# Expert stage: the row words copied by ScalarE, and the next rows' high and low parts made before the second activation and product

## The chip, the cores and the metric

The kernel runs on one core of one Trainium2 chip. The metric is the device time of one execution in microseconds (us), taken as the median of several runs. Beside the runs there is one profiled execution, with a trace of every instruction on every engine; times inside it are counted from the start of its span.

## The reference

The reference is one decoder layer on x of shape (16, 128, 256): gated cross attention, then a gated mixture of experts. Only the second half is touched here:

```python
confidences = sigmoid(einsum('bsh,eh->bse', x, conf_w) + conf_b)
bids = confidences * wealth
top_bids, selected_experts = top_k(bids, 2)
routing_weights = softmax(top_bids)
...
def ffn(gw, uw, dw):                 # one of 8 experts, 256 -> 1024 -> 256
    g = einsum('bsh,ih->bsi', x, gw)
    u = einsum('bsh,ih->bsi', x, uw)
    return einsum('bsi,hi->bsh', silu(g) * u, dw)
output = sum over the 2 chosen experts of routing weight * ffn(x)
x = x + tanh(g_ffn[0]) * output
```

Everything is float32. The kernel computes the expert products in three passes of a rounded format: each operand is split into a high part (the rounded value) and a low part (the value less the high part), and high by high, high by low and low by high are summed.

## The kernel before

**Two stages.** The first stage does attention and routing and scatters each normalised row, with two extra words behind its 256 values (its weight and its token number), into the region of each chosen expert in a table in HBM, `expert_rows`. The second stage, the expert stage, loops over 8 experts, and within an expert over blocks of 128 rows. How many blocks an expert has is read from `ctrl` at run time. In this case there are 38 blocks: experts 0, 1, 3, 5 and 6 have one, expert 2 has two, expert 4 has fifteen and expert 7 sixteen.

**A block on TensorE** (`tensor`, `body`). There is no planner: each engine has its own loop over the same blocks, the order on each engine is the order of the program text, and semaphores tie them. For block n TensorE waits until the rows' high and low parts are there (`x_ok`), then issues: the first half of gate and up (`gate_up(0)`, 12 matmuls), the transposes of the previous block's second product (`act_transposed(1)`, 4), the first half of the down projection of the previous block (`down(0)`, 8 matmuls), the second half of gate and up (`gate_up(1)`, 12), the transposes of the next block's rows (`x_transposed(n + 1)`, 2), the transposes of this block's first product (`act_transposed(0)`, 4), and the second half of the down projection of the previous block (`down(1)`, 8). The first `down(0)` that uses a new expert's down weights stands in the block after that expert's first one, and it waits until both pieces of these weights are split (`dn_split`).

**What ScalarE and VectorE do in a block.** ScalarE (`scalar`) applies silu to each half (`gate`), rounds the transposed product to its high part `a_hi` (`a_part`), rounds the next rows to `x_hi` (`x_part`), and scales half of the output (`y`). VectorE (`vector`) multiplies silu by the up half into `act_s` (`times_up`), subtracts to get the low parts `a_lo` (`a_rest`) and `x_lo` (`x_rest`, which raises `x_ok`), and adds the output into `y_ring` (`y`). `x_rest` also copies the two words per row, `xb[:, DM:ROW]`, into a slot of the ring `meta`, whose address is in a register; SyncE loads the next rows into `xb` once that copy and the transposes are done (`load`).

**What the first block of an expert does besides.** `in_first()` marks it. There the weights of the next expert's gate and up are split: ScalarE rounds four pieces of 128 by 1024 to `w_hi` (L112), VectorE subtracts to get four pieces of `w_lo` (L116), two before `times_up(n, 0)` and two after `a_rest(1, ...)`. The down weights of this expert are split in two pieces: ScalarE rounds one ahead of `gate(n, 1)` and one behind `a_part(0, ...)` (L112), and GpSimd (`gpsimd`) subtracts to get the low halves in `w_dn` (L116), then goes on to `scatter(n)`: it copies ids and rows of a finished block and issues the indirect DMA that adds them to `out`.

Of the kernel before, what the change touches and what calls it, by code (L numbers as in the profile page):

```python
# [13 lines left out]
B, S, DM, H = 16, 128, 256, 8  # L14
# [9 lines left out]
ROW = DM + 2  # L24
# [4 lines left out]
YRING, META = 4, 8  # L29
# [6 lines left out]
ALU, ACT = mybir.AluOpType, mybir.ActivationFunctionType  # L36
# [943 lines left out]
def phase_b(nc, b_ctx, g):  # L980
# [15 lines left out]
    meta, silu, a_hi, a_lo = (early[n] for n in ("meta", "silu", "a_hi", "a_lo"))  # L996
    xb = sb("xb", [P, ROW])
# [23 lines left out]
    def over_blocks(eng, body, before=None):  # L1021

        g = eng.alloc_register(f"block_{eng.engine.value}")
        eng.reg_mov(g, 0)
        first = eng.alloc_register(f"first_{eng.engine.value}")

        def in_first():
            return eng.If_ne(first, 0)

        def blocks(e, slot, has_next):
            eng.reg_mov(first, 1)
            if before:
                before(e)
            n = eng.value_load(ctrl[0:1, bass.ds(e, 1)], min_val=1, max_val=T // P)
            with eng.Fori(0, n) as j:
                body(eng.snap(g, min_val=0, max_val=2 * T // P + E), slot, e, j, has_next, in_first)  # L1040
                eng.reg_mov(first, 0)
                eng.reg_add(g, g, 1)

        with eng.Fori(0, E // 2 - 1) as pair:
            for slot in range(2):
                blocks(2 * pair + slot, slot, (True, True))
        for slot in range(2):
            blocks(E - 2 + slot, slot, (slot == 0, False))
        return g

    def pairs_before(e, slot):

        return (e - slot) // 2

    def count(eng, g):
        return eng.snap(g, min_val=E, max_val=2 * T // P + E)
# [110 lines left out]
    def ring(eng, name, size, start):  # L1167

        r = eng.alloc_register(name)
        eng.reg_mov(r, start)  # L1170

        def turn():
            eng.reg_add(r, r, 1)
            eng.reg_alu(r, r, size - 1, ALU.bitwise_and)

        return (lambda: eng.snap(r, min_val=0, max_val=size - 1)), turn

    def scalar(act):
        at, turn = ring(act, "meta_act", META, META - 1)

        def x_part(n):
            act.wait_ge(xt_ps, n + 2)
            act.activation(x_hi[:, :, :].rearrange("p k s -> p (k s)"), ps_x[:, 0:DM], ACT.Copy).then_inc(x_hi_ok, 1)

        def gate(n, c):
            act.wait_ge(gu_ps, 2 * n + c + 1)
            act.activation(silu[c][:, :], ps_g[c][:, :], ACT.Silu).then_inc(silu_ok, 1)  # L1187

        def a_part(c, at_count):
            act.wait_ge(at_ps, at_count)  # L1190
            act.activation(a_hi[c][:, :, :].rearrange("p k s -> p (k s)"), ps_t[c][:, :], ACT.Copy).then_inc(a_hi_ok, 1)  # L1191

        def y(n):
            act.wait_ge(yb_ps, n + 1)
            w = meta[:, bass.ds(at(), 1), 0:1].rearrange("p a b -> p (a b)")
            act.activation(y_part[:, :], ps_y2[:, DM:2 * DM], ACT.Copy, scale=w).then_inc(part_ok, 1)
            turn()

        act.wait_ge(init_ok, 1)
        act.activation(silu[0][:, :], act_s[1][:, :], ACT.Silu).then_inc(silu_ok, 1)  # L1200
        act.wait_ge(ctrl_ok, 1)
        x_part(0)

        def round_gu(e, slot, pieces):
            act.wait_ge(gu_ld[slot], 16 * (pairs_before(e, slot) + 1))
            for i in pieces:
                round_piece(act, gu_piece(slot, i), gu_hi)

        def round_dn(e, slot, pieces):
            act.wait_ge(dn_ld[slot], 16 * (pairs_before(e, slot) + 1))  # L1210
            for i in pieces:
                round_piece(act, dn_piece(slot, i), dn_hi)

        def body(n, slot, e, j, has_next, in_first):
            if has_next[0]:
                with in_first():
                    act.wait_ge(left_a, 1)
                    round_gu(e + 1, 1 - slot, range(GU_PIECES // 2))
            gate(n, 0)
            a_part(1, 2 * n + 1)  # L1220
            with in_first():
                if has_next[0]:
                    round_gu(e + 1, 1 - slot, range(GU_PIECES // 2, GU_PIECES))
                round_dn(e, slot, range(DN_PIECES // 2))
                if has_next[0]:
                    act.wait_ge(dn_split, DN_PIECES * e + 1)
                    load_dn(act, e + 1, 1 - slot)
            gate(n, 1)
            x_part(n + 1)
            a_part(0, 2 * n + 2)  # L1230
            with in_first():
                round_dn(e, slot, range(DN_PIECES // 2, DN_PIECES))
            y(n)

        g = over_blocks(act, body)
        n = count(act, g)
        a_part(1, 2 * n + 1)
        y(n)

    def vector(dve):  # L1240
        at, turn = ring(dve, "meta_dve", META, META - 1)
        to, turn_to = ring(dve, "meta_to", META, 0)
        y_at, turn_y = ring(dve, "y_dve", YRING, YRING - 1)
        zero = sem("zero")
        dve.sem_inc(meta_ok, 1)
        dve.tensor_copy(meta[:, META - 1, 1:2], pad_id[:, :]).then_inc(zero, 1)
        fill = [meta[:, :, 0], act_s[1][:, :], a_hi[0][:, :, :].bitcast(F32), a_lo[0][:, :, :].bitcast(F32)]
        for ap in fill:
            dve.memset(ap, 0.0).then_inc(zero, 1)
        dve.wait_ge(zero, len(fill) + 1)  # L1250
        for s in (act_ok, a_ok, yb_ok, init_ok):
            dve.sem_inc(s, 1)

        def x_rest(n):
            dve.wait_ge(x_hi_ok, n + 1)
            dve.tensor_copy(meta[:, bass.ds(to(), 1), :].rearrange("p a b -> p (a b)"), xb[:, DM:ROW]).then_inc(meta_ok, 1)
            turn_to()
            dve.tensor_tensor(x_lo[:, :, :].rearrange("p k s -> p (k s)"), ps_x[:, 0:DM],  # L1258
                              x_hi[:, :, :].rearrange("p k s -> p (k s)").bitcast(F32), ALU.subtract).then_inc(x_ok, 1)

        def times_up(n, c):
            dve.wait_ge(silu_ok, 2 * n + c + 2)
            dve.tensor_tensor(act_s[c][:, :], silu[c][:, :], ps_u[c][:, :], ALU.mult).then_inc(act_ok, 1)  # L1263

        def a_rest(c, a_count):
            dve.wait_ge(a_hi_ok, a_count)
            dve.tensor_tensor(a_lo[c][:, :, :].rearrange("p k s -> p (k s)"), ps_t[c][:, :],  # L1267
                              a_hi[c][:, :, :].rearrange("p k s -> p (k s)").bitcast(F32), ALU.subtract).then_inc(a_ok, 1)

        def y(n):  # L1270
            dve.wait_ge(part_ok, n + 1)
            dve.wait_ge(y_copied, n + 1)
            w = meta[:, bass.ds(at(), 1), 0:1].rearrange("p a b -> p (a b)")
            dve.scalar_tensor_tensor(y_ring[:, bass.ds(y_at(), 1), :].rearrange("p a b -> p (a b)"), ps_y2[:, 0:DM], w,  # L1274
                                     y_part[:, :], ALU.mult, ALU.add).then_inc(yb_ok, 1)
            turn()
            turn_y()

        x_rest(0)

        def rest_of_gu(e, slot, pieces):
            for i in pieces:
                dve.wait_ge(gu_hi, GU_PIECES * e + i + 1)
                rest_of_piece(dve, gu_piece(slot, i), gu_split)

        def body(n, slot, e, j, has_next, in_first):
            if has_next[0]:
                with in_first():
                    rest_of_gu(e + 1, 1 - slot, range(GU_PIECES // 2))
            times_up(n, 0)  # L1290
            a_rest(1, 2 * n + 1)
            if has_next[0]:
                with in_first():
                    rest_of_gu(e + 1, 1 - slot, range(GU_PIECES // 2, GU_PIECES))
            times_up(n, 1)
            x_rest(n + 1)
            a_rest(0, 2 * n + 2)
            y(n)

        g = over_blocks(dve, body)  # L1300
        n = count(dve, g)
        a_rest(1, 2 * n + 1)
        y(n)

    def gpsimd(pool):
# [42 lines left out]
        pool.nop(nofuse=True)  # L1348

    return {"sync": sync, "tensor": tensor, "scalar": scalar, "vector": vector, "gpsimd": gpsimd}  # L1350


# [42 lines left out]
```

## Time and profile before

| | |
|---|---|
| median of 3 runs | 555.74 us (555.51 to 556.62) |
| the profiled execution, its own time | 556.19 us |
| its span, first to last instruction | 554.5 us |
| TensorE matmul busy | 501.8 us, 90% of the span |
| VectorE busy | 287.6 us, 52% |
| ScalarE busy | 249.2 us, 45% |
| GpSimd busy | 208.8 us, 38% |
| mean granted TensorE clock | 0.969 of full speed |

The span is the time between the first and the last instruction of the trace; about 1.7 us of the execution lie outside it. Busy shares are means over both stages. The expert stage begins at about 161 us of the span. In the rows, PE is TensorE's matmuls, PEld its weight loads, DVE is VectorE, ACT ScalarE, POOL GpSimd. A row of the timeline gives start, duration, engine, line, operation, the tile written, the tiles read and their shape, how many such instructions are merged, and in brackets how long the engine had been idle before and what ended that.

### The profile page before, as it was taken

Reading aid. Unit: us, or ns where it says so; the run is one execution under the profiler, and the core shown is the slowest. Engines: PE = TensorE matmul, PEld = TensorE weight load, DVE = VectorE, ACT = ScalarE, POOL = GpSimd, SP = SyncE. Lnnn points to the kernel's source line nnn. Section 1 sums busy time; section 2 is a strip of 40 time slices with the busy share of each in tenths; the row PEclk is TensorE's granted clock in tenths of the full one; section 3 lists DMA queues with packets and bytes.
Section 4 is the critical chain, followed back from the end, with each engine's and each line's share of the span. In section 5 each row is a group of like instructions: output and inputs, shape, how many; then the busy total and the mean of one; then the engine's idle time right before and its main releaser. Section 6 shows DMA issues by size and latency. Waiting matters only on the chain.

```text
span 554.5 us, 12014 instructions
## 1 busy us (share of the span) xinstructions
PE 501.8 (90%) x3223; PEld 419.0 (76%) x3224; DVE 287.6 (52%) x708; ACT 249.2 (45%) x660; POOL 208.8 (38%) x238
## 2 busy tenths in 40 slices
PE   4999999999329998999999999989999999999990
PEld 3888888887217777788888888877888888888870
DVE  2768888877716848643333333387333434333330
ACT  1577767777227847532323323276332323232320
POOL 6323556533635757713131212258522121313121
PEclk9999999999759999999999999999999999999996
DMA  8662322111258967411112121553211121111211
GB/s 264 214 219 95 98 83 63 58 50 59 96 143 321 313 219 230 138 29 26 22 28 28 29 28 29 134 161 105 30 29 28 29 28 29 26 23 27 28 19 19
DMA packets 27004, 49.86 MB, mean 90 GB/s; under 512 B 3297, under 2 KB 23905, under 8 KB 24929
## 3 DMA queue, kind: packets, MB, share of 16 engines
q1 hardware_dynamic: 17968, 32.18, 17.5%
q0 software_dynamic: 7296, 9.47, 10.0%
q10 hardware_dynamic: 1712, 7.88, 4.4%
q8 instruction: 13, 0.21, 0.2%
q14 instruction: 15, 0.11, 0.1%
HBM read 36.76 MB, written 12.75 MB: 89 GB/s over the span
## 4 chain that ended last, share of the span: by engine, by line
PE 82%; issue 6%; DMA 3%; DVE 3%; POOL 2%; ACT 1%; SPq 0%; DVEq 0%; POOLq 0%; ACTq 0%
PE ps_g L1110 20%; PE ps_u L1110 19%; PE ps_y L1126 12%; PE ps_t L1116 5%; PE ps_y L1125 5%; PE bank L574 3%; PE bank L583 2%; PE bank L606 2%; PE bank L634 2%; PE bank L565 2%; PE ps_s L599 2%; POOL expert_rows L408 2%; PE ps_x L1100 1%; PE ps_s L591 1%; DMA w_rest_s<-in_w_rest 1%
## 5 line engine op out<-in xcount | busy, mean ns | idle before, releaser
L1263 DVE TENSOR_TENSOR act_s<-silu,ps_u 128x512 f32<-128x512 f32 x76 | 52.2, 687 | 176.7 <-ACT silu L1187 176.7
L1187 ACT ACTIVATE silu<-ps_g 128x512 f32<-128x512 f32 x76 | 45.4, 598 | 190.5 <-PE ps_u L1110 190.5
L1126 PE MATMUL ps_y<-w_dn,a_hi 128*128 (+1 forms) x312 | 117.8, 405 | 1.0 <-DVE y_ring L1274 1.0
L1327 POOL CAST ids<-meta 128x1 int32 x39 | 10.2, 261 | 200.5 <-DVE y_ring L1274 191.2
L1125 PE MATMUL ps_y<-w_dn,a_lo 128*128 (+1 forms) x273 | 79.7, 292 | 0.0
L1311 POOL DMA_INDIRECT out<-y_out,ids x40 | 64.4, 1609 | 30.7 <-POOL y_out L1328 30.4
L1110 PE MATMUL ps_g<-w_hi,x_hi 128*128 128x512 f32 x152 | 62.4, 411 | 7.9 <-DVE x_lo L1258 7.9
L1126 PEld LDWEIGHTS ps_y<-w_dn,a_hi 128*128 128x128 f32 x312 | 58.8, 189 | 9.7 <-DVE y_ring L1274 1.2
L1110 PE MATMUL ps_u<-w_hi,x_hi 128*128 128x512 f32 x152 | 60.8, 400 | 0.0
L1110 PE MATMUL ps_u<-w_lo,x_hi 128*128 128x512 f32 x152 | 60.7, 399 | 0.0
L1110 PE MATMUL ps_g<-w_hi,x_lo 128*128 128x512 f32 x152 | 60.6, 398 | 0.0
L1110 PE MATMUL ps_g<-w_lo,x_hi 128*128 128x512 f32 x152 | 60.4, 397 | 0.0
L1110 PE MATMUL ps_u<-w_hi,x_lo 128*128 128x512 f32 x152 | 60.2, 396 | 0.0
L1125 PEld LDWEIGHTS ps_y<-w_dn,a_lo 128*128 128x128 f32 x273 | 51.4, 188 | 1.8
L1267 DVE TENSOR_TENSOR a_lo<-ps_t,a_hi 128x512 fp32r<-128x512 f32 x77 | 52.5, 682 | 0.1
L116 POOL TENSOR_TENSOR w_dn<-raw,w_dn 128x1024 fp32r<-128x1024 f32 x16 | 42.8, 2687 | 23.3 <-ACT w_dn L112 23.3
L460 ACT ACTIVATE pr<-ps_s,ntop 128x128 f32<-128x128 f32 x128 | 45.2, 375 | 2.8 <-DVE ntop L733 2.8
L1191 ACT ACTIVATE a_hi<-ps_t 128x512 fp32r<-128x512 f32 x77 | 46.1, 599 | 0.0
L1116 PE MATMUL ps_t<-ident,act_s 128*128 128x128 f32 x308 | 46.1, 272 | 0.0
L1116 PEld LDWEIGHTS ps_t<-ident,act_s 128*128 128x128 f32 x308 | 37.2, 141 | 5.3
L1110 PEld LDWEIGHTS ps_g<-w_hi,x_hi 128*128 128x128 f32 x152 | 28.7, 189 | 16.3 <-DVE x_lo L1258 10.5
L116 DVE TENSOR_TENSOR w_lo<-raw,w_hi 128x1024 fp32r<-128x1024 f32 x28 | 34.3, 1267 | 7.4 <-ACT w_hi L112 7.3
(155 smaller groups left out, 913.2 us busy)
## 6 DMA issues: line engine op xcount, KB each, us to landing
raw<-in_w_experts SPq DMA_DIRECT2D x8, 2048.0 KB, 8.6
raw<-in_w_experts ACTq DMA_DIRECT2D x7, 1024.0 KB, 5.1
xb<-expert_rows SPq DMA_DIRECT2D x39, 129.0 KB, 2.0
x_all<-in_x SPq DMA_DIRECT2D x16, 128.0 KB, 4.3
out<-x SPq DMA_DIRECT2D x16, 128.0 KB, 1.7
ctx_s<-in_ctx_t SPq DMA_DIRECT2D x15, 128.0 KB, 2.6
expert_rows<-pad_rows SPq DMA_DIRECT2D x8, 129.0 KB, 2.3
mask_s<-in_mask SPq DMA_DIRECT2D x8, 128.0 KB, 2.2
```

Source lines behind the costliest of these rows:

```text
L116: eng.tensor_tensor(lo, src, hi.bitcast(F32), ALU.subtract).then_inc(done, 1)
L460: ins = act.activation(pr[:, b % 2, h, :], ps_s[:, j, m * S:(m + 1) * S], ACT.Exp, bias=ntop[:, b % 2, h:h + 1], accum_out=rsum[:, b % 2, ...
L574: ins = pe.matmul(ps_v, ctx_s[:, b % LD_RING, kk, :], wv_s[:, kk, :], start=(kk == 0), stop=(kk == KD - 1))
L1110: ins = pe.matmul(bank[:, :], x_part[:, kk, :], w_part[:, at:at + CH], start=(i == 0), stop=(i == len(passes) - 1))
L1116: ins = pe.transpose(ps_t[c][:, n * P:(n + 1) * P], act_s[c][:, n * P:(n + 1) * P], ident[:, :])
L1125: pe.matmul(ps_y2[:, 0:DM], a_lo[c][:, n, :], w[:, 0:DM], start=False, stop=False)
L1126: ins = pe.matmul(ps_y2[:, :], a_hi[c][:, n, :], w, start=(k == 0), stop=(k == KI - 1))
L1187: act.activation(silu[c][:, :], ps_g[c][:, :], ACT.Silu).then_inc(silu_ok, 1)
L1191: act.activation(a_hi[c][:, :, :].rearrange("p k s -> p (k s)"), ps_t[c][:, :], ACT.Copy).then_inc(a_hi_ok, 1)
L1263: dve.tensor_tensor(act_s[c][:, :], silu[c][:, :], ps_u[c][:, :], ALU.mult).then_inc(act_ok, 1)
L1267: dve.tensor_tensor(a_lo[c][:, :, :].rearrange("p k s -> p (k s)"), ps_t[c][:, :], a_hi[c][:, :, :].rearrange("p k s -> p (k s)").bitcast( ...
L1311: pool.indirect_dma_start(out[:, :], bass.IndirectOffsetOnAxis(ap=ids[:, 0:1].bitcast(U32), axis=0), y_out[:, :], None, compute_op=ALU.add ...
```

## The change

The copy of the two words per row moves from VectorE (in `x_rest`) to ScalarE (in `x_part`, behind the rounding of `x_hi`), with its ring register. On ScalarE `x_part(n + 1)` moves ahead of `gate(n, 1)`, and on VectorE `x_rest(n + 1)` moves ahead of `times_up(n, 1)`. ScalarE's `y` gets one more wait, on the copies that ScalarE itself has made.

```diff
     def scalar(act):
         at, turn = ring(act, "meta_act", META, META - 1)
+        to, turn_to = ring(act, "meta_to", META, 0)
 
         def x_part(n):
             act.wait_ge(xt_ps, n + 2)
             act.activation(x_hi[:, :, :].rearrange("p k s -> p (k s)"), ps_x[:, 0:DM], ACT.Copy).then_inc(x_hi_ok, 1)
+            act.activation(meta[:, bass.ds(to(), 1), :].rearrange("p a b -> p (a b)"), xb[:, DM:ROW], ACT.Copy)\
+               .then_inc(meta_ok, 1)
+            turn_to()
...
         def y(n):
             act.wait_ge(yb_ps, n + 1)
+            act.wait_ge(meta_ok, n + 1)
...
+            x_part(n + 1)
             gate(n, 1)
-            x_part(n + 1)
             a_part(0, 2 * n + 2)
...
     def vector(dve):
         at, turn = ring(dve, "meta_dve", META, META - 1)
-        to, turn_to = ring(dve, "meta_to", META, 0)
...
         def x_rest(n):
             dve.wait_ge(x_hi_ok, n + 1)
-            dve.tensor_copy(meta[:, bass.ds(to(), 1), :].rearrange("p a b -> p (a b)"), xb[:, DM:ROW]).then_inc(meta_ok, 1)
-            turn_to()
             dve.tensor_tensor(x_lo[:, :, :].rearrange("p k s -> p (k s)"), ps_x[:, 0:DM],
                               x_hi[:, :, :].rearrange("p k s -> p (k s)").bitcast(F32), ALU.subtract).then_inc(x_ok, 1)
...
+            x_rest(n + 1)
             times_up(n, 1)
-            x_rest(n + 1)
             a_rest(0, 2 * n + 2)
             y(n)
```

## Rows read from the trace of the kernel before

**Rows 1.** TensorE's waits, 160 to 555 us: total us, times, longest.
```profile
PE ps_g L1110 <- DVE x_lo L1258: 7.9, 8, 1.7
```

**Rows 2.** Stretch of expert 4's blocks: length, busy of each engine, clock, DMA, GB/s.
```profile
232.00:362.00 130.00, 130.00 (x686) 108.59 (x684) 47.36 (x97) 40.27 (x83) 28.84 (x40) 1.00 0.22 43
```

**Rows 3.** Timeline, start of the expert stage, TensorE.
```profile
163.46 0.79 PE L1110 MATMUL ps_g<-w_hi,x_hi 128*128 128x512 f32 x1 [1.31 <-DVE x_lo L1258]
```

**Rows 4.** The tile meta: ns min/median/max, first and last start.
```profile
L1256 DVE COPY meta<-xb x39: 160/163/1751, 162.8 to 535.6; 128x2 f32 x39
```

**Rows 5.** Timeline around the end of expert 3's one block.
```profile
213.40 2.36 DVE L116 TENSOR_TENSOR w_lo<-raw,w_hi 128x1024 fp32r<-128x1024 f32 x2
...
214.48 0.38 PE L1100 MATMUL ps_x<-ident,xb 128*128 128x128 f32 x2
214.58 5.77 POOL L116 TENSOR_TENSOR w_dn<-raw,w_dn 128x1024 fp32r<-128x1024 f32 x2 [1.99 <-ACT w_dn L112]
...
214.67 0.60 ACT L1187 ACTIVATE silu<-ps_g 128x512 f32<-128x512 f32 x1 [0.18 <-PE ps_u L1110]
...
215.17 0.38 ACT L1183 ACTIVATE x_hi<-ps_x 128x256 fp32r<-128x256 f32 x1
...
215.43 0.61 ACT L1191 ACTIVATE a_hi<-ps_t 128x512 fp32r<-128x512 f32 x1
...
215.67 0.68 DVE L1263 TENSOR_TENSOR act_s<-silu,ps_u 128x512 f32<-128x512 f32 x1
...
215.91 1.07 ACT L112 ACTIVATE w_dn<-raw 128x1024 fp32r<-128x1024 f32 x1
...
216.27 1.75 DVE L1256 COPY meta<-xb 128x2 f32 x1
216.31 0.39 PE L1126 MATMUL ps_y<-w_dn,a_hi 128*128 x1
...
217.93 0.41 DVE L1258 TENSOR_TENSOR x_lo<-ps_x,x_hi 128x256 fp32r<-128x256 f32 x1
...
218.39 0.51 PE L1110 MATMUL ps_g<-w_hi,x_hi 128*128 128x512 f32 x1 [1.70 <-DVE x_lo L1258]
...
218.74 0.39 PE L1110 MATMUL ps_g<-w_lo,x_hi 128*128 128x512 f32 x1
...
219.65 2.92 DVE L116 TENSOR_TENSOR w_lo<-raw,w_hi 128x1024 fp32r<-128x1024 f32 x2 [0.32 <-ACT w_hi L112]
...
221.66 0.48 PE L1126 MATMUL ps_y<-w_dn,a_hi 128*128 x1
```

**Rows 6.** Timeline, expert 4's down weights and their first use.
```profile
225.53 2.76 POOL L116 TENSOR_TENSOR w_dn<-raw,w_dn 128x1024 fp32r<-128x1024 f32 x1 [0.36 <-ACT w_dn L112]
...
228.55 2.40 POOL L116 TENSOR_TENSOR w_dn<-raw,w_dn 128x1024 fp32r<-128x1024 f32 x1 [0.26 <-ACT w_dn L112]
...
231.96 0.48 PE L1126 MATMUL ps_y<-w_dn,a_hi 128*128 x1
```

**Rows 7.** Timeline, expert 2's down weights and their first use.
```profile
193.74 5.58 POOL L116 TENSOR_TENSOR w_dn<-raw,w_dn 128x1024 fp32r<-128x1024 f32 x2 [2.20 <-ACT w_dn L112]
...
200.64 0.48 PE L1126 MATMUL ps_y<-w_dn,a_hi 128*128 x1
```

**Rows 8.** Timeline, expert 7's second piece of down weights and its first use.
```profile
393.93 2.40 POOL L116 TENSOR_TENSOR w_dn<-raw,w_dn 128x1024 fp32r<-128x1024 f32 x1 [2.53 <-ACT w_dn L112]
...
396.59 0.50 PE L1126 MATMUL ps_y<-w_dn,a_hi 128*128 x1
```

**Rows 9.** Timeline, the end of a later block of expert 7.
```profile
449.99 0.42 DVE L1258 TENSOR_TENSOR x_lo<-ps_x,x_hi 128x256 fp32r<-128x256 f32 x1
...
450.32 0.39 PE L1126 MATMUL ps_y<-w_dn,a_hi 128*128 x1
...
450.80 0.40 PE L1110 MATMUL ps_g<-w_lo,x_hi 128*128 128x512 f32 x1
```

**Rows 10.** A small ScalarE instruction of the first stage: ns min/median/max.
```profile
L490 ACT ACTIVATE ratio<-gap x5: 194/196/204, 100.0 to 147.7; 128x2 f32<-128x2 f32 x5
```

## The prediction, made before the change was run

> **What bounds the kernel now.** I read TensorE's waits first, then the busy time by stretch, then the timeline around the waits. The change lies in the expert stage, and there TensorE sets the end: in the long run of expert 4's blocks it is busy for all of 130 us at full clock (granted clock 1.00, the 2.4 GHz level) [rows 2]. So only what makes TensorE wait in this stage can be won. It waits for `x_lo` eight times, 7.9 us together [rows 1]. One of these is the start of the stage, 1.31 us [rows 3], which is a true chain: rows, transposes, `x_hi`, `x_lo`. The other seven, 6.6 us, all end the first block of an expert (experts 0 to 6), or rather hold up the block behind it.
>
> The reader should see two things in the timeline of expert 3 [rows 5]. `x_hi` is ready at 215.55, yet `x_lo` starts at 217.93. VectorE first multiplies (215.67) and then spends 1.75 us on a copy of 128 by 2 words, which by its median takes 0.16 us [rows 4]. That copy ends at 218.02, when GpSimd is through with the first of its two `w_dn` pieces: both together run from 214.58 to 220.35, one alone takes 2.40 [rows 6], so the first ends at about 217.95. The copy waits for GpSimd's instruction. Second, the wait costs more than its entry: from the last matmul of `down(1)` (216.31) to the second of `gate_up(0)` (218.74) are 2.43 us, and two steps of 0.23 would be 0.47, so 1.96 us are lost where the row shows 1.70. With about 0.26 more for each of the seven, 8.4 us are lost there.
>
> **Part one: the copy leaves VectorE.** What goes is 0.16 us in a quiet block and up to 1.75 in an expert's first block [rows 4]. `x_lo` reads one operand from PSUM; like the multiply at 215.67 (0.68 us while GpSimd works [rows 5]) it does not stretch. On ScalarE the copy is not in the trace; the nearest row is an activation of the same 128 by 2 words, 0.20 us [rows 10], against 0.38 for `x_hi`. From start to start activations here lie about 0.11 us closer than their durations (0.60 gives 0.50, 0.38 gives 0.26 [rows 5]), so I take 0.1 us of ScalarE's time; bounds 0 and, if the register address costs as much as the slowest VectorE copy, 1.75.
>
> The Trainium skill (SBUF — State Buffer, § Who interferes with whom) says that VectorE and GpSimd share a pair of ports as an exclusive lock: a VectorE copy within SBUF takes it, an instruction with one SBUF input does not, and ScalarE never waits for anyone. The trace agrees for the copy (1.75 against 0.16 us); by the rule ScalarE's copy would cost its 0.2 us whatever GpSimd does.
>
> **Part two: the new order.** In expert 3's block the transposes end at 214.86, so `x_hi` runs from 214.90, the copy from 215.16, silu from about 215.3 (now 214.67), `a_hi` from 215.8, and the second `w_dn` rounding from 216.3 (now 215.91): 0.4 us later. VectorE is busy with `w_lo` until it can start the next instruction at 215.67; that is now `x_lo`, done at 216.1. TensorE wants it at 216.54. The wait disappears with some 0.4 us to spare. The multiply ends at about 216.7; TensorE's transposes of it come only behind the 12 matmuls of `gate_up(0)`, from first matmul to `down(0)` 3.27 us (218.39 to 221.66). That later silu and multiply therefore cost nothing; without that cover they would cost 0.6 us a block. SyncE's load of the next rows and ScalarE's extra wait in `y` cost nothing: the words are copied earlier than before, and `y` waits for a copy that its own engine has already made.
>
> **What is late next.** With 1.96 us gone, `down(0)` behind expert 3 would start at 221.66 − 1.96 = 219.70. It needs both `w_dn` pieces, and GpSimd ends the second at 220.35. Nothing in the change makes GpSimd faster. Its first piece started while VectorE's second `w_lo` of the pair was running, which ends at 215.76, and then needs 2.2 us more; the second follows at once, and ScalarE's rounding for it, late by 0.4, ends at 217.4, before GpSimd is free at 217.95. So `down(0)` starts at about 220.45 (0.1 us for the signal; the nearest row is `x_lo`'s end at 218.34 to the matmul at 218.39), and of 1.96 us only 1.2 come out.
>
> Expert 4 follows at once. VectorE's next `w_lo` pair is held until GpSimd ends at 220.35 (2.92 us where an undisturbed pair takes 2.36 [rows 5]), and it is held as long after the change; GpSimd's rows and DMA come behind that pair, so its next first piece still ends near 228.29 and the second, no longer waiting for ScalarE, at about 230.65 instead of 230.95 [rows 6]. `down(0)` starts at 230.75 instead of 231.96: again 1.2 us in all, not 1.2 more. The gain is one slack of GpSimd per run of short experts, not one per expert. Experts 5 and 6 repeat the pattern of 3 and 4 (slacks 1.3 and 1.0): 1.2 us. Experts 0, 1 and 2 end with `w_dn` done at 199.32 and `down(0)` at 200.64, slack 1.32 [rows 7]; carried through the three blocks with the same durations GpSimd ends between 199.1 and 199.3, so 1.3 us, which includes the 0.16 us that the first copy saves at the start.
>
> Expert 7: the slack is 396.59 − 396.33 = 0.26 us [rows 8], and there GpSimd waits for ScalarE, which is 0.3 later plus the signal: 0.1 us lost. Quiet blocks: `x_lo` ends at 450.41, TensorE goes from 450.32 to 450.80, 0.48 us against 0.47 [rows 9]. That is 0.01 us for each of some 30 blocks, 0.3 us, bounds 0 and 0.6.
>
> **The sum.** 1.3 + 1.2 + 1.2 − 0.1 + 0.3 = 3.9 us. The profiled execution took 556.19 us, span 554.5 and 1.7 around it; it would take 552.3. It lies 0.45 above the median, so the median goes from 555.74 to 551.8.
>
> **Rivals.**
>
> *All of the waits come out.* If GpSimd's pieces move forward with TensorE, 8.4 + 0.16 + 0.3 give about 8.8 us: 546.9. For it: GpSimd idles 2 us before its first piece in experts 2 and 3 [rows 5, 7]. Against it: that idle time ends with ScalarE's rounding, whose start does not move within the block.
>
> *The order of the two engines turns.* In expert 3 GpSimd's first piece starts at 214.58, and VectorE's second `w_lo` of the pair 213.40 to 215.76 starts at about 214.57. A few hundredths earlier and GpSimd would go first; `w_lo` would wait some 2.3 us, end at about 218.1, and `x_lo` at 218.5, as late as now. In experts 3 and 5 that takes back 1.2 us each, in the chain of experts 0 to 2 about 1.3. One or two of these leave 1.4 to 2.7 us of gain, 553.0 to 554.3; all leave about 0.2, no change. Against it: both instructions follow the same ScalarE pieces, which do not move against each other. The Trainium skill (SBUF — State Buffer, § Who interferes with whom) has this too: a VectorE instruction with two SBUF inputs contends with GpSimd, and the one that starts first holds the lock throughout; the pair of 2.92 us agrees.
>
> *The copy changes little.* If `x_lo` is in truth held by `w_lo` or by `x_hi`, not by the copy, the waits stay: 555.7. The 1.75 us in the timeline speak against it.
>
> *ScalarE's copy is dear* (the other side). If its register address costs around 2.5 us, then ScalarE's second rounding, with 0.55 us before GpSimd is free (217.40 to 217.95), makes GpSimd 1.85 us later; `down(0)` then comes about 0.6 us later than now in seven experts: 4 us slower, 559.7. It decides from about 1.9 us a copy. Against it: 0.20 us for the same shape.
>
> **How the numbers follow.** My forecast 0.58 (550.2 to 553.2), all waits out 0.10, the order turns 0.18, little change 0.07, a dear copy 0.07. A measurement of this kernel can tell about 0.2%, 1.1 us, from no change. Faster by more than that: 0.58 + 0.10 + 0.13 of the turned order = 0.81; within: 0.07 + 0.05 = 0.12; slower 0.07. The range from 548.8 to 554.9 leaves out most of the first rival, all of the last and no change.
>
> **What would show it.** Right: the waits for `x_lo` fall to one, at the start; a new wait of TensorE in `down(0)` for GpSimd's `w_dn`, some 0.5 to 1 us each at experts 0 to 6; GpSimd's second pieces end where they ended before, measured from the same block's start; ScalarE's copy takes 0.2 us; quiet blocks keep their length. Wrong: no wait for `w_dn` (all waits out); a `w_lo` of over 3 us (the order turned); gaps on ScalarE behind its copy.

## The result: slower by 0.8%, and the profile after

The changed kernel took 560.37 us (median of 4 runs, 557.88 to 563.89) beside 555.62 us (555.14 to 556.62) for the kernel before on the same chip: a ratio of 1.0079, 95% interval 1.0049 to 1.0108. It is slower by 4.7 us where 3.9 us of gain had been forecast, and it lies outside the range. The profiled execution is the fastest of the four: 557.88 us with a span of 556.1, against 556.19 and 554.5 before. The trace therefore shows 1.7 of the 4.7 us; the other 3.0 us (2.5 from after's profiled execution up to its median, 0.6 from before's down to its own) are in executions without a trace.

TensorE's waits in the expert stage of the changed kernel (total us, times, longest), for [rows 1]:

```profile
PE ps_g L1110 <- DVE x_lo L1260: 8.1, 4, 2.7
...
PE ps_y L1126 <- POOL w_dn L116: 0.7, 2, 0.4
```

There were eight waits for `x_lo`, 7.9 us in all; now there are four, and they add up to 8.1. One is the start of the stage (1.00 us against 1.31, [rows 3]). Of the seven at experts 0 to 6, four are gone, as forecast, and the other three have grown. The page says where (columns: busy us, mean ns of one | idle before):

```profile
L116 DVE TENSOR_TENSOR w_lo<-raw,w_hi 128x1024 fp32r<-128x1024 f32 x28 | 41.5, 1523 | 9.0 <-ACT w_hi L112 8.7
```

The same 28 `w_lo` pieces were busy for 34.3 us before (1267 ns each). The 7.2 us more are no work: VectorE sits in the instruction and waits. Here is the timeline of expert 1's block, with the end of the block ahead of it, first of the kernel before (`y_part` is ScalarE's `y`):

```profile
174.70 1.07 ACT L112 ACTIVATE w_dn<-raw 128x1024 fp32r<-128x1024 f32 x1
175.09 0.39 PE L1126 MATMUL ps_y<-w_dn,a_hi 128*128 x1
175.64 0.49 ACT L1196 ACTIVATE y_part<-ps_y,meta 128x256 f32<-128x256 f32 x1
175.84 2.40 POOL L116 TENSOR_TENSOR w_dn<-raw,w_dn 128x1024 fp32r<-128x1024 f32 x1 [0.36 <-ACT w_dn L112]
177.03 2.01 ACT L112 ACTIVATE w_hi<-raw 128x1024 fp32r<-128x1024 f32 x2 [0.90 <-issue]
178.13 2.36 DVE L116 TENSOR_TENSOR w_lo<-raw,w_hi 128x1024 fp32r<-128x1024 f32 x2 [1.23 <-ACT w_hi L112]
181.61 2.35 DVE L116 TENSOR_TENSOR w_lo<-raw,w_hi 128x1024 fp32r<-128x1024 f32 x2
181.85 1.06 ACT L112 ACTIVATE w_dn<-raw 128x1024 fp32r<-128x1024 f32 x1
183.00 5.56 POOL L116 TENSOR_TENSOR w_dn<-raw,w_dn 128x1024 fp32r<-128x1024 f32 x2
```

The same instructions in the changed kernel, and what TensorE then does:

```profile
173.33 1.07 ACT L112 ACTIVATE w_dn<-raw 128x1024 fp32r<-128x1024 f32 x1
173.40 0.39 PE L1126 MATMUL ps_y<-w_dn,a_hi 128*128 x1
174.28 0.48 ACT L1201 ACTIVATE y_part<-ps_y,meta 128x256 f32<-128x256 f32 x1
174.47 2.41 POOL L116 TENSOR_TENSOR w_dn<-raw,w_dn 128x1024 fp32r<-128x1024 f32 x1 [0.65 <-ACT w_dn L112]
175.33 2.01 ACT L112 ACTIVATE w_hi<-raw 128x1024 fp32r<-128x1024 f32 x2 [0.57 <-issue]
176.76 2.36 DVE L116 TENSOR_TENSOR w_lo<-raw,w_hi 128x1024 fp32r<-128x1024 f32 x2 [1.23 <-ACT w_hi L112]
180.09 1.05 ACT L112 ACTIVATE w_dn<-raw 128x1024 fp32r<-128x1024 f32 x1
180.16 1.60 POOL L1313 DMA_INDIRECT out<-y_out,ids  x1 [0.78 <-POOL y_out L1330]
180.24 5.03 DVE L116 TENSOR_TENSOR w_lo<-raw,w_hi 128x1024 fp32r<-128x1024 f32 x2
181.23 2.94 POOL L116 TENSOR_TENSOR w_dn<-raw,w_dn 128x1024 fp32r<-128x1024 f32 x1
185.19 0.41 DVE L1260 TENSOR_TENSOR x_lo<-ps_x,x_hi 128x256 fp32r<-128x256 f32 x1
186.34 0.68 PE L1110 MATMUL ps_g<-w_hi,x_hi 128*128 128x512 f32 x1 [2.68 <-DVE x_lo L1260]
186.81 0.63 PE L1110 MATMUL ps_g<-w_lo,x_hi 128*128 128x512 f32 x1
...
190.09 0.39 PE L1110 MATMUL ps_u<-w_hi,x_hi 128*128 128x512 f32 x1
```

Read the distance from the start of the second `w_lo` pair to the start of GpSimd's first `w_dn`. Half a pair is 1.18 us: there VectorE ends the third piece and begins the fourth. Before, GpSimd asked 1.39 us behind the pair's start (183.00 − 181.61), when the fourth piece had already begun. After, it asks 0.99 us behind it (181.23 − 180.24), while the third still runs; GpSimd gets in between, the fourth piece stands still until GpSimd's instruction ends at 184.17, and the pair takes 5.03 us. `x_lo` is queued behind that pair, and TensorE is behind `x_lo`. I worked out the same distance from the same two rows for each expert:

| expert | distance before | distance after | `w_lo` pair after | wait for `x_lo`, before to after |
|---|---|---|---|---|
| 0 | 1.94 | 1.95 | 2.36 | 0.41 to none |
| 1 | 1.39 | 0.99 | 5.03 | 0.96 to 2.68 |
| 2 | 1.37 | 1.95 | 2.36 | 0.85 to none |
| 3 | 1.18 | 1.34 | 2.35 | 1.70 to none |
| 4 | 1.84 | 0.60 | 4.54 | 0.52 to 1.89 |
| 5 | 1.25 | 1.33 | 2.35 | 1.65 to none |
| 6 | 1.84 | 0.95 | 4.99 | 0.51 to 2.49 |

Every pair with 1.18 us or more is undisturbed, every one below 1 us is broken. The four waits that went were worth 4.61 us, the three that grew added 5.07. Expert 4's block after, where the distance is shortest:

```profile
219.04 2.01 ACT L112 ACTIVATE w_hi<-raw 128x1024 fp32r<-128x1024 f32 x2 [1.03 <-issue]
220.54 2.68 DVE L116 TENSOR_TENSOR w_lo<-raw,w_hi 128x1024 fp32r<-128x1024 f32 x2 [1.78 <-ACT w_hi L112]
223.80 1.06 ACT L112 ACTIVATE w_dn<-raw 128x1024 fp32r<-128x1024 f32 x1
224.35 4.54 DVE L116 TENSOR_TENSOR w_lo<-raw,w_hi 128x1024 fp32r<-128x1024 f32 x2
224.95 2.86 POOL L116 TENSOR_TENSOR w_dn<-raw,w_dn 128x1024 fp32r<-128x1024 f32 x1 [0.28 <-ACT w_dn L112]
```

ScalarE's `w_dn` rounding ends at 224.86, and GpSimd, free by then, starts at once, 0.60 us into VectorE's pair.

The waits alone don't make the loss. Behind expert 1's wait the matmuls are 0.43 us apart, not 0.23: from 186.34 to 190.09 nine of them take 3.75 us instead of 2.1, another 1.65 us. The windows of that wait and of what follows show the clock (length; busy us and instructions of TensorE, its loads, VectorE, ScalarE, GpSimd; granted clock; DMA share; GB/s), and below them the same for expert 6:

```profile
183.66:186.34 2.68, 0.00 (x1) 0.01 (x1) 2.68 (x4) 1.40 (x3) 2.53 (x2) 1.00 0.01 3
186.34:188.00 1.66, 1.66 (x4) 1.38 (x5) 1.65 (x3) 1.55 (x2) 1.66 (x2) 0.54 0.83 197
188.00:189.00 1.00, 1.00 (x4) 0.72 (x4) 1.00 (x2) 0.00 (x0) 1.00 (x2) 0.50 0.98 410
...
385.24:386.00 0.76, 0.76 (x3) 0.67 (x4) 0.76 (x2) 0.00 (x0) 0.76 (x1) 1.00 0.00 0
```

After expert 1's 2.68 us of idling the clock is at 0.54 and 0.50, the 1.2 GHz level; after expert 6's 2.49 us it is still at 1.00.

From one transpose of the rows to the next, the change per block is: the start −0.95 us, expert 0 −0.33, expert 1 +3.21, expert 2 −0.83, expert 3 −1.13, expert 4 +1.37, expert 5 −1.09, expert 6 +1.98, expert 7 +0.30, together +2.5. From the first such transpose to the last it is +2.33 us (372.65 to 374.98), so all the quiet blocks together gave 0.2. The stage itself began 0.73 us earlier in this execution, and 2.33 − 0.73 is the span's 1.6.

Where the order held, the change did what was forecast. This is expert 3's block after, for [rows 5]:

```profile
213.63 2.35 DVE L116 TENSOR_TENSOR w_lo<-raw,w_hi 128x1024 fp32r<-128x1024 f32 x2
214.97 5.64 POOL L116 TENSOR_TENSOR w_dn<-raw,w_dn 128x1024 fp32r<-128x1024 f32 x2 [2.15 <-ACT w_dn L112]
215.53 0.20 ACT L1185 ACTIVATE meta<-xb 128x2 f32 x1
215.90 0.41 DVE L1260 TENSOR_TENSOR x_lo<-ps_x,x_hi 128x256 fp32r<-128x256 f32 x1
216.65 0.39 PE L1126 MATMUL ps_y<-w_dn,a_hi 128*128 x1
217.04 0.49 PE L1110 MATMUL ps_g<-w_hi,x_hi 128*128 128x512 f32 x1
220.86 0.49 PE L1126 MATMUL ps_y<-w_dn,a_hi 128*128 x1 [0.33 <-POOL w_dn L116]
```

`x_lo` is done at 216.31, before TensorE asks; the new wait is in `down(0)`, for GpSimd's second piece, which ends at 220.61.

### The profile page after: what moved, and what is told of

Read it like the earlier page. It is cut to its first block, busy times and chain, and to the rows that moved or that the text cites. A ratio compares the mean times of both kernels' runs of the same rounds, so it can differ in the third digit from the quotient of the medians.

```text
span 556.1 us, 12053 instructions
## 1 busy us (share of the span) xinstructions
PE 502.5 (90%) x3223; PEld 419.6 (75%) x3224; DVE 287.3 (52%) x669; ACT 252.0 (45%) x699; POOL 210.5 (38%) x238
## 4 chain that ended last, share of the span: by engine, by line
PE 79%; issue 7%; POOL 5%; DMA 3%; DVE 2%; ACT 1%; POOLq 0%; SPq 0%; DVEq 0%; ACTq 0%
PE ps_g L1110 18%; PE ps_u L1110 18%; PE ps_y L1126 12%; PE ps_t L1116 5%; PE ps_y L1125 5%; PE bank L574 3%; PE bank L583 2%; PE bank L606 2%; PE bank L634 2%; PE bank L565 2%; POOL w_dn L116 2%; PE ps_s L599 2%; POOL expert_rows L408 2%; PE ps_x L1100 2%; PE ps_s L591 1%
## 5 line engine op out<-in xcount | busy, mean ns | idle before, releaser
L1260 DVE TENSOR_TENSOR x_lo<-ps_x,x_hi 128x256 fp32r<-128x256 f32 x39 | 16.5, 423 | 116.7 <-ACT x_hi L1184 116.7
L1184 ACT ACTIVATE x_hi<-ps_x 128x256 fp32r<-128x256 f32 x39 | 14.9, 383 | 130.6 <-PE ps_x L1100 130.6
L116 POOL TENSOR_TENSOR w_dn<-raw,w_dn 128x1024 fp32r<-128x1024 f32 x16 | 44.3, 2773 | 25.0 <-ACT w_dn L112 24.9
L116 DVE TENSOR_TENSOR w_lo<-raw,w_hi 128x1024 fp32r<-128x1024 f32 x28 | 41.5, 1523 | 9.0 <-ACT w_hi L112 8.7
```

The lines of the kernel that those rows point to most:

```text
L116: eng.tensor_tensor(lo, src, hi.bitcast(F32), ALU.subtract).then_inc(done, 1)
```

## The experiments

**Theory A:** with TensorE's stall gone, GpSimd's first `w_dn` piece is asked for before VectorE's fourth `w_lo` piece begins, and gets in ahead of it. **Theory B**, the rival, puts the loss on the new order of the steps on ScalarE and VectorE, and not on GpSimd getting in between. In the first set of runs the kernel before took 555.95 us, in the second 555.75.

**The changed kernel again**, with no edit, to see whether the same blocks break in another execution.

> The changed kernel once more, for its spread and a second profile. Theory A (the order of GpSimd and VectorE turns): its runs spread over several us again, 557 to 564; in the profile each first block whose w_lo pair behind the product takes over 4 us (instead of 2.36) has a wait of TensorE for x_lo of about 2 to 2.7 us behind it, and where TensorE's clock falls after that wait, about 1.7 us more. Theory B (ScalarE's later instructions, or its copy, cost the time): the runs agree within 0.3% as those of the kernel before do, and the length of a first block doesn't go with the length of the w_lo pair.

560.11 us (558.5 to 560.88), ratio 1.0072 (1.0056 to 1.0089). Its trace has four waits for `x_lo` again, 8.0 us together. The pairs of experts 1, 4 and 6 take 5.04, 4.54 and 4.99 us, all the others 2.35 to 2.89: the same blocks break in both traces.

**The copy alone.** The new order is undone; only the engine of the copy changes.

```diff
 def x_part(n):      # ScalarE
+    act.activation(meta[...], xb[:, DM:ROW], ACT.Copy).then_inc(meta_ok, 1)
 def x_rest(n):      # VectorE
-    dve.tensor_copy(meta[...], xb[:, DM:ROW]).then_inc(meta_ok, 1)
```

> Only the copy moves to ScalarE; the order of before stays. Theory A: x_lo is freed from GpSimd's piece here too, TensorE gets ahead and ScalarE's pieces with it, so the order turns here as well: over 4 us for some w_lo pairs, 555 to 562 with a spread. Theory B (the later silu and product of the new order cost the time): without the new order the gain appears, 551 to 553.

554.51 us (554.16 to 559.76), ratio 0.9972 (0.9960 to 0.9984): faster by 0.28%. Neither theory had that size. Its profiled execution was the longest, 559.76 us. There only expert 6's pair is broken (5.00 us); experts 1 to 5 have distances of 1.24 to 1.39 us, experts 0 to 5 pairs of 2.4 us, so the copy by itself leaves the margin just large enough in most blocks. Something else made that execution long (SyncE's two DMA issues, and TensorE):

```profile
183.61 0.33 SPq L93 DMA_DIRECT2D raw<-in_w_experts  x1
184.71 0.36 SPq L1062 DMA_DIRECT2D xb<-expert_rows  x1
197.18 0.69 PE L1100 MATMUL ps_x<-ident,xb 128*128 128x128 f32 x2 [4.53 <-DMA xb<-expert_rows]
```

A load of rows, issued 1.1 us behind a 2 MB load of weights, landed 12.4 us after its issue where the median is 2.0, and TensorE waited 4.53 us for it. The place behind the large load is not enough to explain this: the traces have fourteen loads of rows issued 1.1 us behind such a load, and the other thirteen landed after 6.6 to 7.1 us, in time. In the late case the 2 MB load itself took 10.9 us, where beside the other thirteen it took 7.3 to 7.9; why is not shown.

**The order alone.** The copy stays on VectorE, ahead of `x_lo`.

```diff
-            gate(n, 1)
             x_part(n + 1)
+            gate(n, 1)
...
-            times_up(n, 1)
             x_rest(n + 1)
+            times_up(n, 1)
```

> Only the order changes; the copy stays on VectorE. Theory A: the copy still waits for GpSimd's first piece, so TensorE's waits for x_lo stay, nothing gets ahead and the order of the two engines doesn't turn: 555 to 556, no w_lo pair over 3 us. Theory B (the new order costs the time): 558 to 561.

555.99 us (554.7 to 559.02), ratio 1.0002 (0.9987 to 1.0017): no change. The waits stay as in [rows 1]:

```profile
PE ps_g L1110 <- DVE x_lo L1258: 8.1, 8, 1.6
```

No pair takes over 2.71 us. The moved steps cost nothing by themselves, which speaks against B; and as long as the copy's wait holds TensorE up, GpSimd doesn't get in between.

**The order of the engines held.** In the changed kernel GpSimd waits for the last `w_lo` piece before it starts `w_dn`. No work is taken away.

```diff
+                if has_next[0]:
+                    pool.wait_ge(gu_split, GU_PIECES * (e + 2))
                 for i in range(DN_PIECES):
                     pool.wait_ge(dn_hi, DN_PIECES * e + i + 1)
```

> The changed kernel, and GpSimd begins an expert's w_dn pieces only when VectorE has ended all four w_lo pieces of the next expert. Theory A: the order can't turn; waits for x_lo fall to the one at the start, waits for w_dn of 0.5 to 1 us come up in down(0), and the time is what the prediction had, 551 to 553, with the small spread of the kernel before. Theory B: one more wait on GpSimd makes it no faster than the changed kernel, 558 or more.

554.27 us (553.52 to 554.96), ratio 0.9969 (0.9959 to 0.9980). One added wait takes 5.8 us off the changed kernel (560.11 in the same set) and turns its loss into a gain of 1.7 us. The time lies between the theories, 1.3 us above A's range and 3.7 below B's; the waits are those that A gave.

```profile
PE ps_y L1126 <- POOL w_dn L116: 4.2, 6, 0.8
PE ps_g L1110 <- DVE x_lo L1260: 1.0, 1, 1.0
```

All seven waits for `x_lo` are gone; only the start is left. In their place are six waits for `w_dn`, the one at expert 1 of 0.65 us, at expert 2 of 0.82. No pair takes over 3.21 us.

**The order turned everywhere.** In the changed kernel VectorE's fourth piece waits for GpSimd's first.

```diff
+                if i == GU_PIECES - 1:
+                    dve.wait_ge(dn_split, DN_PIECES * (e - 1) + 2)
```

> The changed kernel, and VectorE's fourth w_lo piece always waits for GpSimd's first w_dn piece, so that the order is turned in all seven first blocks instead of three. Theory A (the turned order costs the time; three turned blocks stand for about 4.2 us between the changed kernel and the held one, 1.4 each): four more make 564 to 569, and every w_lo pair behind the product takes about 5 us. Rival (the fallen clock of one block alone, or late loads of rows, make the changed kernel slow, not the order): within 1.5 us of the changed kernel, 559 to 562.

569.61 us (568.87 to 571.8), ratio 1.0238 (1.0208 to 1.0267). With all seven turned instead of three the loss is 13.9 us, a little above the 564 to 569 that A gave. From the start of the third piece to the end of the fourth it is 5.1 to 5.7 us in all seven blocks.

```profile
PE ps_g L1110 <- DVE x_lo L1260: 15.5, 8, 2.7
...
384.58 0.79 PE L1110 MATMUL ps_g<-w_hi,x_hi 128*128 128x512 f32 x1 [2.62 <-DVE x_lo L1260]
```

The waits have grown by 7.4 us from the changed kernel's 8.1, while the profiled executions lie 13.9 us apart (557.88 and 571.80). The rest fits the clock. Here are the windows behind expert 0's wait, which ends at 177.85 after 2.14 us, and behind expert 5's of 2.62 us (columns as above):

```profile
177.85:179.10 1.25, 1.25 (x5) 1.04 (x6) 1.25 (x3) 1.25 (x2) 1.25 (x2) 1.00 1.02 210
179.12:182.50 3.38, 3.38 (x11) 2.63 (x9) 2.09 (x2) 0.33 (x2) 2.60 (x3) 0.50 0.92 388
...
384.58:390.70 6.12, 6.12 (x17) 4.90 (x17) 3.50 (x4) 1.57 (x3) 5.33 (x4) 0.50 0.00 0
```

The same happens behind experts 1 and 3 (waits of 2.10 and 2.72 us). TensorE is busy at the lower clock for 16.2 us behind these four waits. At half speed that costs about 8.1 us, an estimate, against the 1.65 us of the one such stretch in the changed kernel; 7.4 + 8.1 − 1.65 is about 13.9.

**The copy alone, with the order held** (the two lines of the held kernel in the one with the copy alone).

> Only the copy moves to ScalarE, and GpSimd's pieces are held until the four w_lo pieces are done. Theory A: with the order of the two engines fixed, the new order of silu and x parts is worth little; the time is that of the held changed kernel within 0.8 us, 553.5 to 555.5. Rival (the new order of the change is what gains once the turning is stopped): 555.5 or more.

553.45 us (552.61 to 559.32), ratio 0.9976 (0.9947 to 1.0004): not to be told from the held kernel (0.9969), nor from the copy alone (0.9972), nor, by its interval, from no change. It lies at the lower edge of the 553.5 to 555.5 that A gave. Its waits for `w_dn` are 3.8 us, six of them, longest 0.7; for `x_lo` only the start is left.

**The kernel before, with the order held**: what the held wait costs by itself.

> The kernel before with the hold alone. It measures what the hold costs: GpSimd's first piece starts 0.1 to 0.3 us later, and with it the copy on VectorE and x_lo, in seven blocks. Theory A: 0.5 to 2 us slower than before, 556.4 to 558; that is the part of the forecast gain which the held kernel gives back. Rival (the hold is free and the gain was forecast too large for another reason): 555.5 to 556.2.

559.55 us (558.01 to 564.32), ratio 1.0069 (1.0041 to 1.0098): 3.8 us slower, more than the 0.5 to 2 us expected. GpSimd's later first piece makes the copy on VectorE wait longer (9.7 us in eight waits, against 7.9). At expert 3 that wait is 2.07 us, as the timeline shows:

```profile
219.21 0.79 PE L1110 MATMUL ps_g<-w_hi,x_hi 128*128 128x512 f32 x1 [2.07 <-DVE x_lo L1258]
```

The clock has fallen behind it, to 0.53 in the window that follows (columns as above):

```profile
219.00:221.00 2.00, 1.79 (x4) 1.49 (x5) 2.00 (x4) 1.95 (x2) 2.00 (x1) 0.53 1.01 426
```

So holding the order is no gain as such: it helps only once nothing on VectorE is behind GpSimd. It also costs the held kernel something, since GpSimd starts later; how much of the gap between its 1.7 us of gain and the 3.9 forecast that is, these runs don't separate.

**A version without the slack.** In the held kernel VectorE takes the second `w_dn` piece, behind its `y`, with a semaphore of its own, and GpSimd only the first.

```diff
             y(n)                                    # VectorE
+            with in_first():
+                dve.wait_ge(dn_hi, DN_PIECES * e + 2)
+                rest_of_piece(dve, dn_piece(slot, 1), dn_rest)
...
-                for i in range(DN_PIECES):          # GpSimd
-                    pool.wait_ge(dn_hi, DN_PIECES * e + i + 1)
-                    rest_of_piece(pool, dn_piece(slot, i), dn_split)
+                pool.wait_ge(dn_hi, DN_PIECES * e + 1)
+                rest_of_piece(pool, dn_piece(slot, 0), dn_split)
```

> The held changed kernel, and VectorE takes the second w_dn piece, behind its y. If GpSimd's second piece is what the held kernel waits for (six waits, 4.2 us), these waits fall to under 1 us and the time to 550.5 to 553. If the loads of the next rows or VectorE itself are next in line, a new wait of TensorE for xb or x_lo takes their place and it stays at 553.5 to 555.

549.35 us (548.91 to 549.66), ratio 0.9874 (0.9846 to 0.9902): 1.3% faster than the kernel before, the fastest of all, and 1.2 us below the 550.5 to 553 expected. In its trace the waits for `w_dn` are gone too, and what is left of TensorE's waits in the expert stage is short:

```profile
PE ps_g L1110 <- DVE x_lo L1264: 1.0, 1, 1.0
PE ps_y L1126 <- DVE y_ring L1280: 0.8, 1, 0.8
```

The eight pieces on VectorE, in the groups of its instructions, take 1.28 us each, where one of GpSimd's takes 2.40 [rows 6]:

```profile
L116 DVE TENSOR_TENSOR w_dn<-raw,w_dn 128x1024 fp32r<-128x1024 f32 x8 | 10.3, 1284 | 0.1
```

## Why the prediction was wrong, by its steps

**What bounds the kernel: right.** The seven waits were the copy's wait for GpSimd. With the copy off VectorE and the order held, all seven are gone; with the order alone changed, all stay.

**The price of ScalarE's copy: right.** All 39 copies take 195 to 197 ns, and silu starts 0.09 us behind the copy's start (182.13 to 182.22); 0.1 us was taken. The dear copy did not come. That its rival time, 559.7 us, lies near the measured 560.37 is chance.

**`x_lo` in time: right in the blocks that kept their order.** In expert 3 it ends 0.57 us before TensorE's next step would start (216.88 − 216.31); 0.4 was forecast.

**GpSimd's second piece as the next late thing: right there too.** In expert 3 it ends 5.79 us behind the transposes (214.82 to 220.61) where it was 5.87 before, and `down(0)` starts 6.04 behind them instead of 7.18: 1.14 us gained of 1.2 forecast, with a wait of 0.33. Expert 5 gained 1.09 of 1.2, with a wait of 0.42.

**The start: too small.** The wait fell by 0.31 us, not by 0.16, and the stage's first twelve matmuls took another 0.62 us less because the clock came up after eight of them instead of eleven; nothing here shows that the change caused this. **Expert 7** lost 0.30 us where 0.1 was forecast, and the quiet blocks gave 0.2 of 0.3.

**The step that failed: "both instructions follow the same ScalarE pieces, which do not move against each other".** With that sentence the rival *The order of the two engines turns* was set at 0.18. It is wrong in both halves. In the blocks that broke, VectorE's second pair doesn't wait for ScalarE: it starts back to back behind VectorE's own `a_lo`, so its place is set by when the first pair began. And that first pair does move against ScalarE's.

Expert 1 shows it. ScalarE's first `w_hi` starts 1.55 us behind the end of TensorE's product before (175.48 to 177.03) and 1.54 after (173.79 to 175.33). VectorE's first `w_lo` hangs on something else, ScalarE's `y_part`: it starts 2.49 us behind the start of that before and 2.48 after, and in the last 1.23 of these VectorE, through with its own `y`, runs only register and branch instructions for the next expert (the last ends at 176.71). `y_part` in turn stands behind the second `w_dn` rounding, the one that Part two had put 0.4 us later and followed only to GpSimd. It starts 0.16 us behind the product before and 0.49 after. So ScalarE's first pair to VectorE's first pair is 1.10 us before and 1.43 after. ScalarE's part from its first pair to the `w_dn` piece hardly changes (4.82 to 4.76). That is 0.33 + 0.06 = 0.39 of the distance that went from 1.39 to 0.99. GpSimd's second piece of the expert before doesn't hold VectorE here: VectorE starts at 176.76, ahead of its end at 176.88, and its pair takes the undisturbed 2.36 us. It would have set nearly the same time, though, as it follows the same rounding.

The two halves of the change add up here. With the copy alone `y_part` starts 0.25 us behind the product and the distance is 1.24; with the order alone it is 0.39 and 1.19. Each leaves the pair undisturbed, and both together do not.

At expert 4 a larger share comes from ScalarE itself: before, it waited for TensorE's stalled products, and its `w_dn` piece came 5.87 us behind its first pair; with the stall gone it comes 4.76 behind it. ScalarE runs 1.11 us ahead. VectorE's first pair starts 0.36 later against ScalarE's (1.14 to 1.50), as VectorE is idle for 1.78 us between its `y` and that pair, where its late `y` before left 0.32. Its second pair follows the first 0.23 sooner: 1.84 − 1.11 − 0.36 + 0.23 is the 0.60 that is left. Expert 6 is the same but for GpSimd, which starts only at 380.25, so that 0.95 is left.

I had named experts 3 and 5 as the thin ones, and their distances grew (1.18 to 1.34, 1.25 to 1.33). Those that broke are experts 1, 4 and 6, each right behind a block that had gained. At experts 4 and 6 gain and break are one chain: with the stall gone, ScalarE moves forward by about 1.1 us against VectorE, and the next block breaks. Behind broken expert 1, expert 2 is sound again at 1.95.

**GpSimd's place was read too late.** For expert 4 the forecast let "GpSimd's rows and DMA come behind that pair" and its first piece end where it ended before. In the changed kernel that piece starts 10.13 us behind the transposes ahead of it (214.82 to 224.95), where it was 11.05. I also took GpSimd to be busy to the end of its indirect DMA's row. At expert 1 that row runs from 180.16 to 181.76, and the row of `w_dn` starts at 181.23; at expert 6 it starts 1.04 us after the DMA's row began (379.21 to 380.25), with 1.57 us of row.

**The price of a turn was mis-sized as well.** I wrote that it only takes the gain back, "as late as now". A turned block waits 1.89 to 2.68 us where the wait before was 0.51 to 0.96, so 1.4 to 2.0 more each, and at expert 1 the clock cost 1.65 on top. The Trainium skill (SBUF — State Buffer, § Who interferes with whom) puts it as "Issue order, not op shape, decides who blocks"; the trace agrees, with the same pair at 2.35 us at a distance of 1.33 and at 5.03 at 0.99.

**What stays open.** Runs of the changed kernel reach 563.89 us, of the copy alone 559.76 and of its held form 559.32; the kernel before has one at 559.14 too, and all eight of the held kernel lie within 1.4 us. One late load of rows was seen, in the one such execution that has a trace; whether the others are of that kind was not shown. That the copy alone gains 0.28%, the order alone nothing, and both together lose 0.7%, fits the distances (copy alone: 1.24 at expert 1 and 1.34 at expert 4; both: 0.99 and 0.60). That the later `w_dn` rounding takes the last tenths at expert 1 is read from the traces of five kernels; no run moved that rounding by itself.

## What to carry to other kernels

Before taking a stall away, list the pairs of instructions on engines that block each other, and for each the distance by which the right one now goes first; then move every engine by its own chain, since one that was stalled jumps ahead, while another, whose start hangs on a different instruction, doesn't. If a distance can fall below what is needed, order the pair with a semaphore; and when the trace names the engine that is late next, give part of its work to one that is idle, as the fastest version here did.

## What the hardware showed that I had not expected

- **GpSimd gets in between two back-to-back instructions of VectorE.** VectorE's two pieces have no gap in the trace, yet a `w_dn` of GpSimd asked for during the first goes ahead of the second (a pair of 5.03 us against 2.35).
- **GpSimd starts its next instruction before its indirect DMA's row ends**: 1.07 us and 1.04 us after the row began, for rows of 1.60 and 1.57 us. That instruction then ends 2.41 us behind the end of the DMA's row in both cases (181.76 to 184.17, 380.78 to 383.19), as long as an undisturbed one takes, so its work may begin only there; VectorE's fourth piece stood still behind it all the same.
- **Waits of nearly the same length end at different clocks.** Behind 1.70 ([rows 5], in the kernel before) and 1.89 us the steps stayed at 0.23 us, and behind 2.49 us the clock was 1.00; behind 2.07, 2.62 and 2.68 us it was about 0.5, behind 2.14 us it fell to 0.50 after another 1.3 us at 1.00, and at expert 1 the fall cost 1.65 us. An idle time of TensorE near 2 us can cost more than its entry among the waits.
- **A small load behind a large one**: a load of 128 rows, 1.1 us behind a 2 MB load, took 6.6 to 7.1 us from issue to landing in thirteen of fourteen cases and 12.4 us in one, where the median of these loads is 2.0.
